# Score products ahead of the attention-output transposes in a windowed-attention stack

**Profiler page.** How to read it: one execution, slowest core, us unless ns; L and a number is a source line. 1 busy time by engine, 2 the same in 40 slices (tenths; PEclk the granted TensorE clock), 3 DMA queues, 4 the chain that set the end, 5 groups by cost and what they waited for, 6 DMA issues and landing times. The chain is left out here.

```text
span 6564.3 us, 212423 instructions
## 1 busy us (share of the span) xinstructions
PE 5802.4 (88%) x78176; PEld 3425.5 (52%) x78176; DVE 4884.6 (74%) x9914; ACT 4024.8 (61%) x8862; POOL 2412.3 (37%) x3081
## 2 busy tenths in 40 slices
PE   6997799989999988998898999868999949998888
PEld 2443566666666666666666666533444423435555
DVE  7886788888888888888888888776666568874444
ACT  3664677777777777777777777744444425662221
POOL 1322555555555555555555555511121212320000
PEclk8998999999999999999999999989999979999999
DMA  3110322222222222222222222224222121110000
GB/s 75 42 39 16 80 59 60 72 62 58 61 71 62 59 68 66 58 61 74 61 59 60 73 61 58 61 75 139 68 68 74 42 61 39 42 30 30 0 0 13
DMA packets 326523, 370.40 MB, mean 56 GB/s; under 512 B 80209, under 2 KB 219601, under 8 KB 325585
## 3 DMA queue, kind: packets, MB, share of 16 engines
q1 hardware_dynamic: 325584, 357.87, 21.2%
HBM read 115.64 MB, written 39.85 MB: 24 GB/s over the span
## 5 line engine op out<-in xcount | busy, mean ns | idle before, releaser
L1652 PE MATMUL pA_local<-wqkv_local,xsT_local 128*128 128x512 f32 x2304 | 1191.3, 613 | 80.2 <-issue 62.0
L1611 POOL TENSOR_TENSOR rot_local<-raw_local,tab_local 128x512 f32<-128x512 f32 x768 | 962.7, 1275 | 673.7 <-DVE qk_local L1936 673.7
L1619 POOL TENSOR_TENSOR qk_local<-qk_local,inv_local 128x1024 f32<-128x1024 f32 x384 | 728.1, 1912 | 1013.7 <-DVE inv_local L1975 1013.7
L1813 ACT ACTIVATE raw_local<-pA_local 128x512 f32<-128x512 f32 x768 | 459.6, 641 | 460.2 <-PE pA_local L1652 447.7
L1853 ACT ACTIVATE pr_local<-pS_local,mx_local 128x64 f32<-128x64 f32 x3072 | 647.6, 370 | 3.7 <-DVE mx_local L1987 3.7
L1936 DVE TENSOR_TENSOR qk_local<-raw_local,tab_local 128x512 f32<-128x512 f32 x768 | 622.1, 849 | 2.8 <-ACT raw_local L1813 2.7
L857 DVE TENSOR_REDUCE peaks_low_rank<-ring_low_rank 128x1 f32<-128x512 f32 (+3 forms) x608 | 398.0, 663 | 268.6 <-PE ring_low_rank L743 156.3
L943 ACT ACTIVATE prob_low_rank<-s_low_rank 128x1024 f32<-128x1024 f32 (+3 forms) x384 | 310.1, 810 | 419.0 <-PE s_low_rank L793 387.9
L1951 DVE TENSOR_REDUCE ssq_local<-sq_local 128x16 f32<-128x1024 f32 x384 | 465.6, 1213 | 109.6 <-ACT sq_local L1818 107.1
L1686 PEld LDWEIGHTS pT_local<-ident,qk_local 128*128 128x128 f32 x3072 | 354.0, 142 | 300.0 <-POOL qk_local L1619 160.0
L1652 PEld LDWEIGHTS pA_local<-wqkv_local,xsT_local 128*128 128x128 f32 x2304 | 371.7, 191 | 256.4 <-issue 213.8
(11 more groups left out here) (404 smaller groups left out, 12077.0 us busy)
## 6 DMA issues: line engine op xcount, KB each, us to landing
v_local<-vt_local SPq DMA_DIRECT2D x3072, 64.0 KB
scratch_low<-split_low_rank SPq DMA_DIRECT2D x64, 384.0 KB, 2.6
k_low_rank<-scratch_low SPq DMA_DIRECT2D x128, 128.0 KB
q_low_rank<-scratch_low SPq DMA_DIRECT2D x32, 384.0 KB
k_mha<-scratch_mha SPq DMA_DIRECT2D x96, 96.0 KB
wqkv_local<-in_local_wqkv SPq DMA_DIRECT2D x36, 256.0 KB, 3.6
k_rope<-scratch_mha SPq DMA_DIRECT2D x96, 96.0 KB
q_low_rank<-scratch_low SPq DMA_DIRECT2D x32, 256.0 KB
```

Source lines behind the costliest of these rows:

```text
L1611: ins_ = pool.tensor_tensor(ro[:, :, m * half:(m + 1) * half], rw[:, :, (1 - m) * half:(2 - m) * half], sine, ALU.mult)
L1619: pool.tensor_tensor(part, part, inv[:, m, :].unsqueeze(2).broadcast_to([P, H, DH]), ALU.mult).then_inc(scaled[m].sem, 1)
L1652: pe.matmul(bank_of(now, "p", j)[:], xsT[a.s % 4][:, 0:P], wqkv[:, j * CW:(j + 1) * CW], start=True, stop=True) \
L1813: act.activation(raw[:, j, :], bank_of(now, "p", j)[:], ACT.Copy).then_inc(raw_ready.sem, 1)
```

**Timings so far.**

| what | before |
|---|---|
| time, median of 3 runs | 6590.15 us (6588.68 to 6594.46) |
| time of the profiled execution | 6566.09 us |
| its span | 6564.3 us |
| granted TensorE clock, mean | 0.967 of full speed |
| TensorE busy | 5802.4 us (88%) |
| VectorE busy | 4884.6 us (74%) |
| ScalarE busy | 4024.8 us (61%) |
| GpSimd busy | 2412.3 us (37%) |

**Computes.**

```python
def attn_layer(x, Wqkv, qs, ksc, Wo):
    qkv = x @ Wqkv                       # 16 heads of 64
    q, k, v = ...
    q = l2norm(q) * qs
    k = l2norm(k) * ksc
    q = q * cos * scale + rotate_half(q) * sin * scale
    k = k * cos * inv + rotate_half(k) * sin * inv
    out = local_attention(q, k, v)       # windows of 32, each with the window before it
    return out @ Wo

def local_attention(q, k, v):
    sim = jnp.einsum('bhwie,bhwje->bhwij', bq, bk2) * QK_SCALE
    sim = jnp.where(mask, -jnp.finfo(sim.dtype).max, sim)
    attn = jax.nn.softmax(sim, -1)
    out = jnp.einsum('bhwij,bhwje->bhwie', attn, bv2)

def ffn_layer(x, g, bln, W1, b1, W2, b2):
    xn = (x - mu) / jnp.sqrt(var + 1e-05) * g + bln
    a, gate = jnp.split(xn @ W1 + b1, 2, -1)
    return a * jax.nn.gelu(gate, approximate=False) @ W2 + b2
```

**Change tried.** The call of `turn_att` for the tile `b2` moves within TensorE's step. It stood behind the fifth projection and ahead of the first two feed-forward products; it now stands behind the scores of `b1`. The instructions, their operands and their waits are the same, and the order of the other engines is not touched.

```diff
@@ -1775,13 +1775,13 @@
                 if a:
                     project_(now, 4)
                 wide = now.g and now.stage in (1, 2)
-                if b2:
-                    turn_att(now)
                 if wide:
                     feed_up(now, 0)
                     feed_up(now, 1)
                 if b1:
                     scores(b1)
+                if b2:
+                    turn_att(now)
                 if wide:
                     feed_up(now, 2)
                 if a:
```

**After the run.** Run time went up by 2.6%.

The kernel with the change takes 6760.15 us (median of 4 runs, 6758.91 to 6760.52) where the kernel before takes 6589.41 us (median of 4, 6584.97 to 6594.46): 171 us more, a ratio of 1.0264 with a 95% interval of 1.0252 to 1.0277. The forecast had the sign, and 81 us instead of 171; the time lies outside its range.

The account below looks back on a forecast made before the run. A ring of waits through all engines, about 18.7 us for each of 192 tiles, was taken as the bound. A price of 115 us less a gain of 34 us gave 81 us more: 6671 us, range 6610 to 6740.

Parts of the forecast that it names:

- the price of the gelu step: In one tile of four, the late copy delays ScalarE by 2.4 us after deductions: 48 x 2.4 = 115 us.
- two discounts: In the gelu tile, 0.97 us of slack and TensorE's half-hidden 1.76 us stall reduce the 4.2 us delay to 2.4 us.
- Where the loss falls: In the tile with the gelu, ScalarE's copy of the transposed attention output ends 4.2 us later, near 2001.2.
- Slack of 0.97 us taken off: On ScalarE ahead of the next eviction, slack takes up 0.97 us of the copy's delay, leaving 3.2 us.
- Half of TensorE's stall inside the mixing hidden: TensorE's 1.76 us stall inside the next mixing may be hidden in about half the cases, leaving 2.4 us of 3.2.
- 34 us gained by earlier scores: Scores move up by about 1.1 us, gaining 0.7 us in one tile of four: 48 x 0.7 = 34 us.
- the eviction stays where it is: ScalarE's eviction of the sixth projection, ahead of the exponentials, does not move, so the gain counts in one tile of four.
- The strongest way to the other side: Stalls absorb the late copy, earlier maxima win 96 x 0.67 = 64 us: 6526 us; chance 0.11 for faster by over 0.2%.

**Why the prediction had the right sign and less than half of the size.**

**The main cause.** In the step with the gelus, one of four (the gelu step), ScalarE runs its program in the order copy of the transposed attention output, table load, three gelus, table load, next input, values, exponentials. The change makes the transposes wait behind two feed-forward products, which themselves wait for the normalized rows, and behind the scores. The copy then ends 3.90 us later, and all behind it starts later: the exponentials by 4.17 us, and the step is 4.16 us longer. With the new order in the gelu steps alone the kernel took 6777.59 us, 2.98% or 196 us more than before; with the new order in all steps but those it took 6563.33 us, 0.25% less than before. So the whole loss of 171 us lies in 48 of the 192 steps. The step of the prediction that failed is the price of the gelu step: it was put at 2.4 us, 115 us in all, after two discounts, where 4.1 us, 196 us in all, were measured. A gain of 34 us in the other steps, where 16 were measured, took more off the sum.

The Trainium skill says the same of the engine (PSUM — Partial Sum Buffer, section Engine vs sequencer instructions): "ScalarE/VectorE/GpSimdE queues are strict FIFO". The trace agrees: ScalarE sat idle for 3.96 us ahead of the copy while two gelus had their input.

**Where the loss falls: right.** The prediction put it into the gelu step, by the late copy, and gave the copy a delay of 4.2 us there. With the new order in the gelu steps alone its end comes 3.90 us later in the median. The exponentials come 4.17 us later; of the 0.27 us more (0.21 us in the means) the third gelu gives nearly all, for its mean wait for its product grows from 0.85 to 1.06 us.

**Slack of 0.97 us taken off: wrong.** It was read from one step, where ScalarE's eviction of the next tile's first projection waited 0.97 us for TensorE. Over 47 gelu steps of the kernel before, that wait is zero in the median and 0.14 us in the mean, and ten of them have one at all; the next gelu step in the trace shows none:

```profile
2083.56 1.21 ACT L1813 ACTIVATE raw_local<-pA_local 128x512 f32<-128x512 f32 x2
```

And even in a step that has it, it isn't free: the projection that ends this wait stands on TensorE behind the third feed-forward product, which waits for the first gelu, so it moves back as well. With the new order in the gelu steps alone it starts 4.7 us later in the mean, and the wait is still there, 0.11 us in the mean.

**Half of TensorE's stall inside the mixing hidden, 0.8 us off: wrong.** The prediction let a stall of 1.76 us, which has no releaser in the trace and stands inside the products with v, hide part of the delay (half of it would be 0.88 us, and leave 2.35 us instead of 2.4). The stalls of over 1.2 us inside the mixing sum to 125 us (68 of them, from the start of one weight load to that of the next) before and 129 us (70) after. They don't shrink when TensorE waits more elsewhere. The two discounts turned 4.2 us into 2.4; without them 48 x 4.2 = 202 us, beside 196 measured.

**34 us gained by earlier scores: 16 us, and in other places.** The prediction let the exponentials start 0.7 us earlier in one tile of four, since the scores end earlier and ScalarE's eviction of the sixth projection ahead of them stays where it is. The scores do end earlier: VectorE's wait for them fell from 181.4 to 134.9 us with the new order outside the gelu steps, and TensorE's wait for GpSimd ahead of the q and k transposes fell from 57.8 to 9.2 us (matmul row). But the exponentials had waited for the maxima only once in the kernel before, 3.7 us in all. They stand behind ScalarE's eviction of the sixth projection, which stands behind the copy and the fetch of the next input, and does not stay where it is. With the new order outside the gelu steps the copy ends 2.3 us later in stage 0 and 3.5 us later in stage 2, the exponentials start 0.35 and 0.50 us later, and those steps are 0.38 and 0.43 us longer. What is gained is 0.68 us in the gelu step, since q and k of its tile are ready earlier (k copied at 7.14 instead of 8.12 us), and 0.33 us in stage 3. The sum is -0.20 us for four steps, 48 x 0.20 = 10 us, beside 16 measured (10 to 23 by the interval of that ratio). So the step of the prediction that failed here is that the eviction stays where it is.

**The strongest way to the other side (6526 us: the late copy absorbed, and 64 us won since the waits that lead from one tile to the next get shorter in every second tile): refuted.** With the new order in the gelu steps alone nothing was absorbed, and with the new order in all the others 16 us were won.

**What undoing the block on ScalarE gives.** With the gelus ahead of the copy, and TensorE's changed order kept, the kernel took 1.95% more than before instead of 2.64%. The exponentials came 2.67 us earlier, but TensorE then waited 90.2 us for the copy ahead of the output product. The late transposes hold up what stands behind the copy on ScalarE, or what stands behind the copy's reader on TensorE; the new order on ScalarE moves part of the price from the one to the other. With the transposes of the gelu steps behind the two feed-forward products but ahead of the scores the kernel took 1.13% more, with the old order in all other steps: the copy 1.77 us later, the step 1.63 us longer, at a mean granted clock no lower than before.

How the loss of 4.17 us splits exactly between the late copy and TensorE's lower clock was not run; by the distance from the copy's end to the exponentials, 6.12 us before and 6.39 with the new order in the gelu steps, all that comes behind the copy, the clock among it, adds 0.27 us.

**What to carry to other kernels.**

When an instruction moves back on one engine, look up its reader on the next engine and read everything that stands behind that reader in program order: the price is paid by those, here by gelus and exponentials that don't use the transposed data at all. ScalarE's copy waited 3.4 us in total for the transposes before the change. That says that the transposes were nearly always done when ScalarE came to them, not by how much, nor what a later copy costs; both are found step by step. Moved back by 2.3 us in a step without gelus (stage 0), the copy delayed the exponentials by 0.35 us; moved back by 3.90 us in the gelu step, by 4.17 us. Take slack off a forecast only if it stands in most steps, and only if what ends it doesn't hang on the thing that is delayed. And what is ready earlier gains nothing where the engine that reads it has other work ahead of it.

**What the runs showed of the hardware.**

The granted clock of TensorE in stretches of the gelu step after the change (columns: stretch and its length; busy time and instructions of PE, PEld, DVE, ACT and POOL; granted clock, DMA share, GB/s):

```profile
2063.00:2067.00 4.00, 4.00 (x134) 2.38 (x134) 2.75 (x4) 0.77 (x2) 2.77 (x3) 1.00 0.29 70
2067.00:2070.80 3.80, 1.14 (x19) 0.85 (x8) 3.56 (x5) 3.03 (x5) 0.89 (x2) 0.95 0.29 71
2070.80:2073.00 2.20, 2.13 (x3) 1.09 (x4) 1.42 (x8) 0.61 (x3) 0.46 (x1) 0.50 0.00 0
2073.00:2076.00 3.00, 3.00 (x18) 2.16 (x17) 0.00 (x0) 2.97 (x6) 3.00 (x2) 0.86 0.02 5
```

After 2.74 us of idle time TensorE runs at 0.50 of its clock, the level of 1.2 GHz, for the 2.20 us of the third row, and the two passes of the third feed-forward product take 2.07 us there, where the kernel before has 1.13 us for them at a clock of 1.00. Of the kernel before:

```profile
2076.57 1.13 PE L1753 MATMUL pA_local<-xnT_local,w_local 128*128 128x512 f32 x2
...
2077.74 0.69 ACT L1845 ACTIVATE gate_local<-pA_local,b_local 128x512 f32<-128x512 f32 x1 [0.87 <-PE pA_local L1753]
...
2076.50:2078.40 1.90, 1.90 (x18) 0.87 (x6) 1.63 (x3) 1.03 (x2) 0.00 (x0) 1.00 0.43 108
```

The third gelu waits 1.59 us here and 0.87 us there. It is not in every such step: 47 passes of the feed-forward products took over 0.9 us after the change, 6 before. Where it is, the wait for ScalarE is followed by a second cost, though little beside the first.

The Trainium skill gives 1283 ns for a load of ScalarE's function table and adds 1380 ns for a drain (ScalarE: Activation LUTs, section What ACT_TABLE_LOAD costs). The load agrees with the 1.28 us here. The drain does not show: the load at 2068.84 ends at 2070.12 and the gelu starts at 2070.13.

TensorE's stalls inside the mixing, with no releaser in the trace, are nearly the same in number and sum before and after the change (68 with 125 us, 70 with 129 us), however long TensorE waits elsewhere in the step. What they are was not tried.
